# Constants loaded ahead of the tiles, and token norms kept as columns, in the opening of an attention and FFN layer

## The edit

The four small constants are issued behind the first token tile instead of around all four, and ScalarE waits for them only at its fifth tile. The latent weights wait for tiles 0 and 1, the weights of head 0 for the third tile's variance, those of head 1 for the 14th normalised tile; the output bias waits for the last latents. The sums of squares come out as columns (a token a partition), so that root and reciprocal take four columns; VectorE writes them onto four diagonals, and a matmul of ones in f32 broadcasts them over the partitions into PSUM, where `latent` reads them. The unscaled latents have two buffers, and block 0 is begun on its first two tiles. The two Q blocks of head 0 move ahead, the first behind the eighth transposed tile, the second behind the last latents; K and V have a new order and more banks.

```diff
 
 
 def first_plan():
-    jobs = [("Q", 0, 0), ("Q", 0, 1), ("K", 0, 0), ("K", 0, 1), ("V", 0, 0), ("K", 0, 2), ("K", 0, 3), ("V", 0, 1),
-            ("N", 0), ("V", 0, 2), ("V", 0, 3), ("X", 0), ("V", 0, 4), ("V", 0, 5), ("Y", 0)]
-    return jobs + [("V", 0, tt) for tt in range(6, 16)]
+
+    jobs = [("K", 0, 0), ("K", 0, 1), ("V", 0, 0), ("K", 0, 2), ("V", 0, 1), ("V", 0, 2), ("V", 0, 3), ("K", 0, 3),
+            ("V", 0, 4), ("V", 0, 5), ("V", 0, 6), ("N", 0), ("V", 0, 7), ("V", 0, 8), ("X", 0), ("V", 0, 9),
+            ("V", 0, 10), ("Y", 0)]
+    jobs += [("V", 0, tt) for tt in range(11, 16)]
+    return [(job, 6 + i % 2 if i < 8 else 4 + i % 4) for i, job in enumerate(jobs)]
 
 
 UNITS = {"Q": 16, "K": 4, "V": 4, "N": 3, "X": 1, "Y": 1, "O": 4, "P": 16}
...
     X = [at(f"X{i}", 2048, F32, o_ot + 8192 * i) for i in range(4)]
     XOT = [at("XOTa", 8192, BF16, o_vb0), at("XOTb", 8192, BF16, o_vb1)]
     WKVA = [at(f"WKVA{i}", 2048, BF16, o_wolo + 4096 * i) for i in range(4)]
-    LATU = at("LATU", 2048, F32, o_wolo + 16384)
+    LATU = [at("LATUa", 2048, F32, o_wolo + 16384), at("LATUb", 2048, F32, o_bc)]
     LSQ = at("LSQ", 2048, BF16, o_wolo + 24576)
-    RS = at("RS", 512, F32, o_wolo + 28672)
+    DIAG = at("DIAG", 512, F32, o_wolo + 28672)
     XH = [at(f"XH{i}", 2048, BF16, o_ksq + 4096 * i) for i in range(4)]
 
     WO = ([at(f"WO{i}", 2048, BF16, o_wolo + 4096 * i) for i in range(8)]
...
     M2 = small("M2", 1)
     DG = small("DG", 2)
     ONEF = small("ONEF", 128)
+    SDL = small("SDL", 16)
+    RSL = small("RSL", 16)
     NBS = small("NBS", 2)
     XX = small("XX", 1)
     Y0 = small("Y0", 1)
...
     EVICTED = {"T": s_t, "Q": v_q, "K": s_k, "N": v_n, "X": v_x, "Y": v_y, "V": v_v, "O": s_o, "P": v_add}
 
     PLAN = [head_plan(h) for h in range(16)]
-    order = [(("T", n, half), 6 + half) for n in range(16) for half in range(2)]
-    order += [(job, 5 + i % 3) for i, job in enumerate(first_plan())]
+    order = []
+    for n in range(16):
+        order += [(("T", n, half), 6 + half) for half in range(2)]
+        if n in (7, 15):
+            order.append((("Q", 0, n // 8), 6))
+    order += first_plan()
     for h in range(16):
         for st in PLAN[h][0]:
             order += [(job, 6 + job[2] % 2 if job[0] == "P" else 6 if job[0] == "Q" else 7)
...
     FIDX = {x: i for i, x in enumerate(FFN)}
 
     def sync_prog(e):
-        e.dma_start(out=CB[:, :], in_=cb_d.ap()[:, :]).then_inc(d_idb, 16)
         for n in range(4):
             e.dma_start(out=X[n][:, :], in_=xq_d.ap()[n * 128:(n + 1) * 128, :]).then_inc(d_x[n], 16)
-        e.dma_start(out=CF[:, :], in_=cf_d.ap()[:, :]).then_inc(d_const, 16)
-        e.dma_start(out=C2s[0:64, :], in_=c2_d.ap()[:, :]).then_inc(d_const, 16)
-        e.dma_start(out=M2s[0:64, :], in_=m2_d.ap()[:, :]).then_inc(d_const, 16)
+            if n == 0:
+                e.dma_start(out=CB[:, :], in_=cb_d.ap()[:, :]).then_inc(d_idb, 16)
+                e.dma_start(out=CF[:, :], in_=cf_d.ap()[:, :]).then_inc(d_const, 16)
+                e.dma_start(out=C2s[0:64, :], in_=c2_d.ap()[:, :]).then_inc(d_const, 16)
+                e.dma_start(out=M2s[0:64, :], in_=m2_d.ap()[:, :]).then_inc(d_const, 16)
         for n in range(4, 16):
             src = xq_d if n < 8 else xo_d
             e.wait_ge(v_xh, n - 3)
             e.dma_start(out=X[n % 4][:, :], in_=src.ap()[(n % 8) * 128:(n % 8 + 1) * 128, :]).then_inc(d_x[n % 4], 16)
+        e.wait_ge(v_latt, 16)
         e.dma_start(out=OUTB[:, :], in_=A(outb_d, 0, [[0, 128], [1, 2048]])).then_inc(d_outb, 16)
         for t in range(8):
             if t < 2:
...
 
     def gpsimd_prog(e):
         for dl in range(4):
+            e.wait_ge(d_x[dl // 2], 16)
             e.dma_start(out=WKVA[dl][:, :], in_=wkva_d.ap()[dl, :, :]).then_inc(d_wkva[dl], 16)
 
         def load_wo(c0, c1):
...
                         in_=dn_d.ap()[db, :, k * 4096:(k + 1) * 4096]).then_inc(d_dn[db % 2], 16)
 
         for h in range(16):
-            if h >= 3:
+            if h == 0:
+                e.wait_ge(v_var, 3)
+            elif h == 1:
+                e.wait_ge(v_xh, 14)
+            elif h >= 3:
                 e.wait_ge(t_q, count(("Q", h - 3, 1)))
             e.dma_start(out=WQ[h % 3][:, :], in_=wq_d.ap()[h, :, :]).then_inc(d_wq[h % 3], 16)
             if h >= 2:
...
             e.tensor_scalar(XH[n % 4][:, :], X[n % 4][:, :], MV[n % 4][:, 0:1], RSTD[:, n % 8:n % 8 + 1],
                             Op.subtract, Op.mult).then_inc(v_xh, 1)
 
+        def diagonal(tb):
+            r = RSL[:, 4 * tb:4 * tb + 4]
+            e.wait_ge(s_rs, tb + 1)
+            chain(e.reciprocal(r, SDL[:, 4 * tb:4 * tb + 4]))
+            if tb > 0:
+                e.wait_ge(t_bc, tb)
+            for i in range(4):
+                ins = e.tensor_scalar(DIAG[:, i * 128:(i + 1) * 128], IDF, RSL[:, 4 * tb + i:4 * tb + i + 1], None,
+                                      Op.mult)
+            ins.then_inc(v_diag, 1)
+
         def latent(tb):
-            e.wait_ge(s_rs, tb + 1)
-            chain(e.reciprocal(RS[:, :], RS[:, :]))
+            e.wait_ge(t_bc, tb + 1)
             for dl in range(4):
                 e.wait_ge(s_lat, 4 * tb + dl + 1)
                 e.tensor_mul(LATT[:, dl * 2048 + tb * 512:dl * 2048 + tb * 512 + 512],
-                             LATU[:, dl * 512:(dl + 1) * 512], RS[:, :]).then_inc(v_latt, 1)
+                             LATU[tb % 2][:, dl * 512:(dl + 1) * 512], bank(5)).then_inc(v_latt, 1)
 
         def evict(job):
             kind = job[0]
...
             if n == 5:
                 e.wait_ge(t_rope, 1)
                 chain(e.tensor_copy(WROPE[64:128, 0:16], PS[64:128, 5 * 512:5 * 512 + 16]))
-                e.tensor_mul(WQBG[:, 0:16], WROPE[:, 0:16], WQB).then_inc(v_wqb, 1)
-            if n in (8, 12):
+                chain(e.tensor_mul(WQBG[:, 0:16], WROPE[:, 0:16], WQB))
+            if n == 7:
+                evict(("Q", 0, 0))
+            if n in (9, 13):
+                diagonal(n // 4 - 2)
+            if n in (10, 14):
                 latent(n // 4 - 2)
+        diagonal(2)
         latent(2)
         e.wait_ge(t_lat, 16)
         for g in range(2):
             e.memset(A(VB[g], 128, [[8320, 128], [VW, 64]]), 1.0).then_inc(v_ones, 1)
-        e.wait_ge(v_wqb, 1)
-        for job in first_plan():
+        evict(("Q", 0, 1))
+        diagonal(3)
+        latent(3)
+        for job, _ in first_plan():
             evict(job)
-            if job == ("Q", 0, 1):
-                latent(3)
         def add(t, d):
             r = RES[t % 4]
             if d == 0:
...
             if tb > 0:
                 e.wait_ge(t_ss, tb)
             e.activation(LSQ[:, dl * 512:(dl + 1) * 512], bank(dl), AFT.Square).then_inc(s_lsq, 1)
-            if tb > 0:
-                e.wait_ge(v_latt, 4 * tb)
-            e.activation(LATU[:, dl * 512:(dl + 1) * 512], bank(dl), AFT.Identity,
+            if tb > 1:
+                e.wait_ge(v_latt, 4 * (tb - 1))
+            e.activation(LATU[tb % 2][:, dl * 512:(dl + 1) * 512], bank(dl), AFT.Identity,
                          scale=NORMW[:, dl:dl + 1]).then_inc(s_lat, 1)
 
         def rms(tb):
             e.wait_ge(t_ss, tb + 1)
-            if tb > 0:
-                e.wait_ge(v_latt, 4 * tb)
-            e.activation(RS[:, :], bank(4), AFT.Sqrt, bias=EPSC[:, 1:2], scale=1.0 / 512).then_inc(s_rs, 1)
+            e.activation(SDL[:, 4 * tb:4 * tb + 4], bank(4, 0, 4), AFT.Sqrt, bias=EPSC[:, 1:2],
+                         scale=1.0 / 512).then_inc(s_rs, 1)
 
         def evict(job):
             if job[0] == "K":
...
             e.activation(p_ap(gs, off, w), A(PS, (gs % 2) * 1024 + off, [[4096, 128], [512, 2], [1, w]]), AFT.Exp,
                          bias=NEGB[:, h % 2:h % 2 + 1], scale=SS).then_inc(s_exp, 1)
 
-        e.wait_ge(d_const, 48)
         sqrt_var(0)
-        for n in range(4):
-            sqrt_var(n + 1)
+        for n in range(16):
+            if n < 15:
+                sqrt_var(n + 1)
+            if n == 4:
+                e.wait_ge(d_const, 48)
+            if n >= 4:
+                lat_out(n // 4 - 1, n % 4)
             transposed(n)
-        for tb in range(4):
-            for dl in range(4):
-                if dl == 0 and tb > 0:
-                    rms(tb - 1)
-                lat_out(tb, dl)
-                n = 4 * (tb + 1) + dl
-                if n < 16:
-                    if n + 1 < 16:
-                        sqrt_var(n + 1)
-                    transposed(n)
+            if n in (8, 12):
+                rms(n // 4 - 2)
+        for dl in range(4):
+            lat_out(3, dl)
+            if dl == 0:
+                rms(2)
         rms(3)
-        for job in first_plan():
+        for job, _ in first_plan():
             evict(job)
         exps(0)
         for h in range(16):
...
                 return XQT[:, c * 1024 + tb * 512:c * 1024 + tb * 512 + 512]
```

(78 more changed lines are left out.)

## The program it belongs to

```python
def rmsnorm(x, w):
    return x * jax.lax.rsqrt(jnp.mean(x * x, axis=-1, keepdims=True) + EPS) * w
...
    lat = rmsnorm(x @ wkv_a_w.T, norm_w)          # 2048 -> 512
    kv = lat @ wkv_b_w.T
    q = (x @ wq_w.T + wq_b).reshape(B, S, H, DH)  # 16 heads of 128
    q = jnp.concatenate([q[..., :DN], apply_rope(q[..., DN:], freqs[:H])], axis=-1)
    k, v = jnp.split(kv, 2, axis=-1)
...
    scores = jnp.einsum('bqhd,bkhd->bhqk', q, k) * scale
    scores = jnp.where(mask, scores, jnp.float32(-jnp.inf))
    attn = jax.nn.softmax(scores, axis=-1)
    o = jnp.einsum('bhqk,bkhd->bqhd', attn, v).reshape(B, S, H * DH)
    return o @ out_w.T + out_b
...
x = L0_attn_x                                     # (4, 2048, 2048) f32
x = x + attn(_layernorm(x, axis=-1))
x = x + ffn(_layernorm(x, axis=-1))               # 2048 -> 6144 -> 2048, fp8 weights
```

## The kernel as it stood

| what | value |
|---|---|
| time, median of 3 (range) | 1783.73 us (1777.84 to 1787.31) |
| the profiled execution's own time | 1775.28 us |
| its span, slowest core (5); cores 1758.7 to 1773.8 | 1773.8 us |
| TensorE busy in the span | 1618.8 us, 91% |
| TensorE busy, and granted clock, 80 to 100 us | 12.12 us, 0.83 |
| moved by DMA, 0 to 20 and 20 to 40 us | 204 and 205 GB/s |
| VectorE reciprocal of a block's 128x512 norms (line 480), x4 | 3350 ns each |

### One profiled run, no edit

The page is one execution under the profiler, slowest core; times in us unless marked ns, Lnnn a source line. Parts: engine busy times, 40 slices in busy tenths (PEclk is TensorE's granted clock), DMA queues, the critical chain, the costliest instruction groups (busy, mean ns, idle before and its releaser), DMA issues.

```text
span 1773.8 us, 23076 instructions; the slowest of 8 cores (1758.7 to 1773.8 us)
## 1 busy us (share of the span) xinstructions
PE 1618.8 (91%) x8914; PEld 781.4 (44%) x8914; DVE 486.0 (27%) x1013; ACT 367.3 (21%) x496; POOL 105.2 (6%) x140
## 2 busy tenths in 40 slices
PE   0768888888888979999999999999999999999999
PEld 0433444444444544444444444444444444444444
DVE  2773544444444455531111111111111111111111
ACT  0443344444444541111010100101010000000000
POOL 1000000000000022300000000000000000000000
PEclk9979999999999989999999999999999999999999
DMA  9620224211111249334436454464443254748310
GB/s 202 226 95 1 43 40 78 52 29 18 19 28 17 50 101 200 128 98 45 38 34 60 41 54 42 42 60 43 41 40 32 24 49 95 77 92 96 80 48 36
DMA packets 33097, 115.03 MB, mean 65 GB/s; under 512 B 3744, under 2 KB 6112, under 8 KB 28640
## 3 DMA queue, kind: packets, MB, share of 16 engines
q0 software_dynamic: 18432, 60.83, 30.9%
q1 hardware_dynamic: 14560, 52.73, 8.8%
HBM read 233.08 MB, written 16.78 MB: 141 GB/s over the span
## 4 chain that ended last, share of the span: by engine, by line
PE 86%; DVE 6%; issue 3%; DMA 2%; ACT 2%; DVEq 0%; SPq 0%; ACTq 0%
PE PS L949 19%; PE PS L929 19%; PE PS L935 19%; PE PS L780 6%; PE PS L911 5%; PE PS L799 4%; PE PS L789 3%; PE PS L757 3%; PE PS L841 3%; PE PS L862 2%; DMA M2s<-m 2%; PE PS L740 1%; ACT OT L677 1%; PE PS L822 1%; DMA X<-xq 1%
## 5 line engine op out<-in xcount | busy, mean ns | idle before, releaser
L929 PE MATMUL PS<-X2T,W 128*128 128x512 bf16 x1536 | 347.2, 379 | 1.1 <-DVE RES L583 1.1
L935 PE MATMUL PS<-X2T,W 128*128 128x512 bf16 x1536 | 347.2, 379 | 0.0
L621 DVE SCALAR_TENSOR_TENSOR FUSE<-PS,CF,SIL 128x512 bf16<-128x512 f32 x96 | 72.1, 751 | 589.8 <-PE PS L935 581.3
L929 PEld LDWEIGHTS PS<-X2T,W 128*128 128x128 fp8e4 x1536 | 150.2, 98 | 182.2 <-issue 1.5
L935 PEld LDWEIGHTS PS<-X2T,W 128*128 128x128 fp8e4 x1536 | 150.3, 98 | 181.3
L688 ACT ACTIVATE P<-PS,NEGB 128x1024 bf16<-128x1024 f32 x192 | 172.5, 903 | 196.0 <-PE PS L841 160.2
L725 ACT ACTIVATE SIL<-PS,CF 128x512 bf16<-128x512 f32 x96 | 66.1, 689 | 584.5 <-PE PS L929 584.5
L949 PE MATMUL PS<-WDa,FUSE 128*128 128x512 fp8e4 x768 | 166.1, 379 | 1.2 <-DVE FUSE L621 1.2
L949 PE MATMUL PS<-WDb,FUSE 128*128 128x512 fp8e4 x768 | 166.1, 379 | 0.0
L780 PE MATMUL PS<-XQT,WQ 128*128 128x512 bf16 x512 | 142.0, 389 | 4.5 <-DVE QBb L492 2.4
L949 PEld LDWEIGHTS PS<-WDa,FUSE 128*128 128x128 bf16 x768 | 75.0, 98 | 92.1 <-issue 1.6
(11 more groups left out here) (116 smaller groups left out, 1136.7 us busy)
## 6 DMA issues: line engine op xcount, KB each, us to landing
W<-gu POOLq DMA_DIRECT2D x48, 512.0 KB, 8.4
X<-xq SPq DMA_DIRECT2D x8, 1024.0 KB, 11.6
WQ<-wq POOLq DMA_DIRECT2D x16, 512.0 KB, 5.3
X<-xo SPq DMA_DIRECT2D x8, 1024.0 KB, 5.2
WO<-wo POOLq DMA_DIRECT2D x16, 512.0 KB, 8.9
RES<-xq SPq DMA_DIRECT2D x8, 1024.0 KB, 11.7
res_scr<-RES SPq DMA_DIRECT2D x8, 1024.0 KB, 5.7
RB<-res_scr SPq DMA_DIRECT2D x32, 256.0 KB, 4.2
```

The lines of the kernel that those rows point to most:

```text
L621: e.scalar_tensor_tensor(FUSE[:, io * 1024 + qb * 512:io * 1024 + qb * 512 + 512], bank(2 * (f % 3) + 1), USC[:, io:io + 1], SIL[f % 3][:, ...
L929: mm = e.matmul(bank(2 * (f % 3)), W8[io % 4][:, c * 128:(c + 1) * 128], X2T[:, c * 1024 + qb * 512:c * 1024 + qb * 512 + 512], start=(c = ...
L935: mm = e.matmul(bank(2 * (f % 3) + 1), W8[io % 4][:, 2048 + c * 128:2048 + (c + 1) * 128], X2T[:, c * 1024 + qb * 512:c * 1024 + qb * 512 ...
```

## Timing with the edit

Run time went down by 2.5%.

The change takes 1737.78 us (1737.24 to 1741.75) where the kernel before took 1782.47 us beside it: ratio 0.9754, 95% interval 0.9723 to 0.9784, 44.7 us less.

The account below looks back on a forecast made before the run. Up to the first scores it took a chain between engines, then TensorE, as the bound; gains of 12, 3, twice 7.5 and 6.5 us, summed as 36.5 to 39, gave 1745 us, between 1728 and 1761.

Parts of the forecast that it names:

- The opening is bound by a load, and the constants free it: Opening up to the fifth token tile: square roots start with the first tile, fifth tile at 39 us, 12 us gained.
- The step that failed: Opening: about 7.7 MB ahead of the fifth tile at 205 GB/s, 37 us, 43 with the first head's weights, taken as 39.
- 3 us gained from the fifth tile to the second block: Fifth tile to second group of latents: 26 us instead of 29, with the first Q block there and VectorE waiting for it.
- A group of four tiles at 25 us, 7.5 us gained twice: Later groups of four tiles: without the long reciprocal 25 us instead of 32.5, some waiting included, 7.5 us gained twice.
- 6.5 us from the last group to the scores: Last group to first scores: 44 us instead of 50.6, with one Q block earlier but a stall for the last broadcast.
- Nothing behind the scores changes: The part after the first scores: no change in time, so 0 us gained there.
- The stall of TensorE that was foreseen for the last broadcast: Last group to scores: a stall for the last broadcast, counted within the expected 44 us, no size of its own.
- The rival, new waits of VectorE in program order that cost 10 us in each of three groups: Opening groups: VectorE stalls for Q block, diagonal and broadcast, with slower cold matmuls, give about 1793 us; slower had chance 0.03.

## Review

### Why the prediction was right, and which of its terms were not

**Main cause.** Of the 44.7 us, 31.9 are gained in the opening; the rest is put down, by inference, to slower executions of the kernel before. The first scores begin 31.9 us earlier (192.7 to 160.8 us, means of eight cores), and 19.7 us of that are there when the fifth token tile arrives (50.3 to 30.6 us). From there to the second block's latents 4.2 us are lost, in the two groups of four tiles that follow 4.2 and 7.9 us are gained, and from the last group to the scores 4.3 us. Two parts of the change make the 19.7 us at the fifth tile, about half each: the constants issued early, and the weights held back. With the constants moved alone the fifth tile came 11.3 us earlier; with the constants put back late in the changed kernel, so that the held loads acted without them, 8.3 us; with both and nothing else, 20.0 us, and the scores 18.7 us earlier on the four cores that kept a full clock there. The other 13 us at the scores (31.9 less 18.7) are the column norms (5.7 us: with the norms kept as rows again, inverted by the 3.35 us reciprocal, the scores came at 166.5 instead of 160.8 us) and, as what is left and not isolated, some 7 us for the order of work and the second buffer. Within the two moves nothing was tried apart: not the constants' place in the queue from ScalarE's later wait for them, nor the held latent weights from the held weights of the heads.

**The opening is bound by a load, and the constants free it: right, but sized 12 us where 19.7 were measured.** The step that failed counted 7.7 MB of tiles, latent weights and constants ahead of the fifth tile and priced them at the 205 GB/s of the kernel before, which gave 37 us, taken as 39. The bytes were nearly right, the rate was not: by 31.4 us the profiled core of the changed kernel had moved 7.5 MB, at 238 GB/s, 5.9 MB on the queue of tiles and constants and 1.5 MB on that of the weights. The kernel before had moved 7.9 MB by 38 us, 4.5 and 3.4 MB. A megabyte of weights is dearer than one of tiles. The queues of the changed kernel, 0 to 170 us (packets, MB, share of 16 engines):

```profile
q1 hardware_dynamic: 2896, 18.13, 32.2%
q0 software_dynamic: 1872, 5.64, 20.0%
```

That is 54.7 us for 18.13 MB on the queue of the tiles, 3.0 us a MB, and 34.0 us for 5.64 MB on that of the weights (read as f32, written as bf16), 6.0 us a MB. An estimate at these prices gives 27 of the 31.4 us and 34 of the 38 us. Holding weights back therefore frees twice the time that their written bytes suggest at the price of tiles, and the changed kernel moved 235 and 251 GB/s in its first two stretches of 20 us, where the kernel before moved 204 and 205. With the weights no longer held back the second tile's statistics began at 23.5 us, with the hold at 13.5 us: the two queues share the engines, and the tiles lose. The Trainium skill names the sharing, in "DMA: Bandwidth & Descriptors", section "Queues, rings and completion order": each DMA engine goes round the queues that have work. The runs agree, with these 10 us.

**3 us gained from the fifth tile to the second block: wrong, about 4 us lost.** On the two profiled cores this stretch went from 29.3 us to 33.4 us (31.44 to 64.85). Its ends in the kernel before, VectorE and then TensorE:

```profile
51.39 2.47 DVE L465 BATCH_NORM_STATS2 BNSa<-X 128x6 f32<-128x512 f32 x4 [2.91 <-DMA X<-xq]
```

```profile
80.72 3.61 PE L757 MATMUL PS<-XQT,WKVA 128*128 128x512 bf16 x16 [2.54 <-ACT XQT L651]
```

The first Q block was in the forecast's sum, and VectorE did wait 5.96 us for it; two waits for loads were not, 4.12 us of TensorE for latent weights that land at 39.8 us, and tiles that arrive 6.0 to 6.3 us apart, slower than VectorE's 4.34 us. But the loss follows the order of work more than the loads. In the kernels with the old order the stretch took 29.8 us (before), 30.5 (constants moved alone) and 30.7 (both moves alone), as means; in all with the new order it took 33.2 to 34.4 us, with the weights held or not and with the constants early or late. The new order puts 3.61 us of the Q block on TensorE there, and the expected gain of 3 us shows in none of them.

**A group of four tiles at 25 us, 7.5 us gained twice: nearly right in sum, 13.0 for 15.** The groups took 25.7 and 23.5 us on the profiled core, instead of 29.8 and 32.5; the forecast had counted the 32.5 us of the second for both. With the row norms put back TensorE again waited 4.19 us for a tile. In the first group the reciprocal is then all of the gain (means: 30.1 us before, 30.2 with row norms put back, 25.9 with all of the change), in the second about half of it (31.5, 27.8 and 23.6 us); the rest there is the order and the second buffer.

**6.5 us from the last group to the scores: 4.3 us measured (51.0 to 46.7, means).** The stall of TensorE that was foreseen for the last broadcast is there, 3.51 us. The column norms cost 3.0 us in this stretch, which takes 43.7 us with row norms put back.

**Nothing behind the scores changes: right in the profiles, not in the timed runs.** Mean span less first scores is 1572.8 us before and 1571.1 us after. But the timed gain is 44.7 us, 12.8 more than the opening's, since the kernel before differs from set to set: 1771.27 us in one later set of runs and 1785.61 us in another, on another chip, against 1737.78 and 1736.61 us for the change, the latter on that second chip too. In the slower set 36 of the 48 cores in its executions ran at a mean clock of 0.964 to 0.971 instead of 0.978 or more, 4 to 30 us longer each. The changed kernel never showed that. For the set in which 44.7 us were measured no clock of the timed runs of the kernel before is on record, so that its 12.8 us have the same origin is inferred. That the forecast of 1745 us came within 7 us of the median is therefore partly luck: the start was sized 8 us too small and the stretch to the second block 7 us too well, the opening gave 31.9 us where 36.5 were summed, and the spread of the kernel before, which the forecast put at nothing, added the rest.

**The rival, new waits of VectorE in program order that cost 10 us in each of three groups, did not come.** The waits are there (5.96 us for Q, up to 11.33 us for a root), but TensorE waited no more than 2.22 us for a normalised tile after 65 us. The price of this rival, about 1793 us, was not worked out: 30 us on 1745 give 1775, and no row was named for the rest.

### What to carry to other kernels

Where an opening waits for a small load, look at what stands ahead of it on every queue: moving the small load and holding back the large ones that nobody needs yet gave 11 and 8 us at the fifth tile here, and neither gave the other's. Before putting a price on bytes, take each queue's own time per MB from the profile. A value per token that is inverted as a column and broadcast by a matmul costs VectorE 0.18 + 0.88 us instead of 3.35 us; it gave some 4 us in each of two blocks, where that reciprocal stood between tiles, and cost 3 us in the last stretch, where TensorE waits for the broadcast and the product behind it. And a timed gain depends on the kernel that it is measured against: here 44.7 and 49.0 us were timed where the opening gave 32.

### What the runs showed of the hardware that was not expected

TensorE's granted clock can stay at 0.81 for some 160 us on a pair of cores, between its two levels of 1.2 and 2.4 GHz, while the engine is busy for 59 to 100% of each 10 us, with short dips to 0.50 behind idle time. In the kernel before with the constants moved and the loads held, cores 0 and 1 stood there from about 118 to 280 us and cores 4 and 5 from about 85 to 245 us, through the end of the opening and into the first heads; cores 2, 3, 6 and 7 of the same execution did not, and took 12 to 27 us less. On the four it came after gaps in which the clock was at 0.50 (near 76 and 108 us), which the other cores had as well. The Trainium skill, in "TensorE: Matmul & The Clock Gate", section "Seeing it yourself", describes a third state of 13/16 (81.2%) that takes a whole die and holds while the load lasts. The level agrees; in this trace it took two cores of a die and ended under load. By the mean clock, other executions of the same kernel and of the kernel before had two, four, six or all eight cores low. That the slower cores of the kernel before had the same stretch is inferred from that mean, since no trace of such an execution was taken; the size fits, since 160 us at 0.81 lower the mean over 1763 us by 0.017, from 0.981 to 0.964. Such means, 0.963 to 0.971, showed on one of two chips only, and there not in the changed kernel; why that is spared is open, and was not tried.
